# Start of a tiled attention pipeline: row statistics regrouped, the position network reordered, its table stored in halves from two queues

### What is the reference?

```python
def _L0_cond_ref(x, mask, g_norm, Wq, Wkv, q_scale, k_scale, null_kv, null_attn_bias, w0, b0, g0, w1, b1, g1, w2, b2, Wout, g_out):
    def rel_pos_bias(n, w0, b0, g0, w1, b1, g1, w2, b2, dtype):
        pos = jnp.arange(-n + 1, n, dtype=dtype)[:, None]
        h = jax.nn.silu(ln(pos @ w0 + b0, g0))
        h = jax.nn.silu(ln(h @ w1 + b1, g1))
        h = h @ w2 + b2
        i = jnp.arange(n)
        return jnp.transpose(h[i[:, None] - i[None, :] + n - 1], (2, 0, 1))
    xn = ln(x, g_norm)
    q = (xn @ Wq).reshape(b, n, HEADS, DIM_HEAD).transpose(0, 2, 1, 3)   # HEADS 16, DIM_HEAD 64
    k, v = jnp.split(xn @ Wkv, 2, axis=-1)
    ... # null key and value in front, q and k normalised and scaled
    sim = jnp.einsum('bhid,bjd->bhij', q, k) * SCALE + attn_bias   # rel_pos_bias and the null bias
    ... # causal and key masks
    out = jnp.einsum('bhij,bjd->bhid', jax.nn.softmax(sim, axis=-1), v)
    return ln(out.transpose(0, 2, 1, 3).reshape(b, n, HEADS * DIM_HEAD) @ Wout, g_out)

x = x + _L0_attn_ref(_L0_cond_ref(x, ...), Wq, Wk, Wv, Wo, decay_logit, out_scale)
x = x + _L0_ffn_ref(_L0_cond2_ref(x, ...), W1, b1, W2, b2)
```

### What was edited?

The groups of row statistics become (0, 2), (2, 4), (4, 8), (8, 12), (12, 16): tiles 0 and 1 are taken together at the start. VectorE's `row_stats` of groups 2 to 4 move from the end of a step to the place before the normalisation of queries and keys, group 1 stands behind the values of step -1; GpSimd's `norm_rows` move from the ends of steps to the place before the subtraction of the row maxima, and `late_constants` to behind the first `mask_bias`. The position network's last layers are taken before the first and second bank of the first projection instead of the second and third, with the engines' set-up work reordered to match. The relative table's store is made in two halves of eight heads, one issued from SyncE, one from ScalarE behind the first square. The lower part of the output weights is made in two halves, and the folded value weights' split moves from step 0 to steps 1 and 2.

```diff
     return (bank[3 + 2 * r], 0) if c == LAST_PAIR else (bank[2 - r], c * NK)
-X_GROUPS = ((0, 1), (1, 2), (2, 4), (4, 8), (8, 12), (12, NT))
+X_GROUPS = ((0, 2), (2, 4), (4, 8), (8, 12), (12, NT))
...
 block = ctx.enter_context(nc.Block())
+
+def store_ladder(e, n):
+    heads = slice(n * H // 2, (n + 1) * H // 2)
+    ladder = relT[heads, S - 1:2 * S - 1]
+    ladder = bass.AP(tensor=ladder.tensor, offset=ladder.offset, ap=[ladder.ap[0], [-1, S], [1, S]])
+    e.dma_start(rel_dram.ap()[heads, :, :], ladder).then_inc(sems['st_rel'], 16)
...
     e.wait_ge(sems['v_lin'], 1)
-    ladder = relT[:, S - 1:2 * S - 1]
-    ladder = bass.AP(tensor=ladder.tensor, offset=ladder.offset, ap=[ladder.ap[0], [-1, S], [1, S]])
-    e.dma_start(rel_dram.ap(), ladder).then_inc(sems['st_rel'], 16)
-    e.wait_ge(sems['st_rel'], 16 * 1)
+    store_ladder(e, 0)
+    e.wait_ge(sems['st_rel'], 16 * 2)
     by_pair = rel_dram.ap().rearrange('(c r) i j -> i c r j', r=2)
...
         e.wait_ge(sems['p_tables'], upto('p_tables'))
-        norm_rows(1)
         e.tensor_copy(bias[:, :, S:NK], nullb.rearrange('p (h o) -> p h o', o=1)).then_inc(sems['pc'], 1)
...
         row_constants()
-        late_constants()
...
         mask_bias(0)
+        norm_rows(1)
+        late_constants()
     after_keys = {0: first_bias}
...
+    before_exponents = {1: lambda: norm_rows(2), 2: lambda: norm_rows(3), 3: lambda: norm_rows(4)}
+
     def after_first_scores():
-        norm_rows(2)
         e.wait_ge(sems['t_fold'], 3)
...
     def mask_decay():
-        norm_rows(4)
         e.wait_ge(sems['a_decay'], 3)
...
     def after_second_scores():
-        norm_rows(3)
-        e.wait_ge(sems['v_lower'], 1)
+        e.wait_ge(sems['v_lower'], 2)
...
             split_unit(part[0])
+        at_step(before_exponents, i)
         if live(0):
...
             mask_bias(i + 1)
-    pipeline(e, body, {-2: after_norm0, -1: after_first_projection, 0: after_first_scores, 1: after_second_scores, 2: mask_decay, 3: lambda: norm_rows(5)})
+    pipeline(e, body, {-2: after_norm0, -1: after_first_projection, 0: after_first_scores, 1: after_second_scores, 2: mask_decay})
     e.wait_ge(sems['st_zero'], 16 * ZPARTS)
...
-    def before_first_squares():
+    def after_first_xn():
         e.wait_ge(sems['ld_qkv'], 16 * 2)
         qkv_upper(2)
+    after_xn = {-1: after_first_xn}
+
+    def before_first_squares():
         e.wait_ge(sems['ld_q2'], 16 * 1)
         qkv_upper(1)
+        silu(1)
         qkv_upper(0)
-        silu(1)
+
+    def after_first_square():
+        e.wait_ge(sems['v_lin'], 1)
+        store_ladder(e, 1)
+        e.activation(warm[:, 1:2], half[:, 0:1], ACT.Exp).then_inc(sems['a_warm'], 1)
+    after_keys_square = {-1: after_first_square}
...
         e.wait_ge(sems['a_tables'], upto('a_tables'))
-    before_squares = {-1: before_first_squares, 0: wvo_upper, NT: lambda: x_upper(1)}
-
-    def warm_exp():
-        e.activation(warm[:, 1:2], half[:, 0:1], ACT.Exp).then_inc(sems['a_warm'], 1)
+    before_squares = {-1: before_first_squares, 1: wvo_upper, NT: lambda: x_upper(1)}
...
             e.activation(xn[:, :], at_tile(xs, i + 1), ACT.Identity, bias=at_col(nbx, i + 1), scale=at_col(rsx, i + 1)).then_inc(sems['xn'], 1)
+        at_step(after_xn, i)
         if live(0):
...
                 e.activation(sq[:, QH * c:QH * c + n, :], bank[1 + c][:, 0:n * DH].rearrange('p (h d) -> p h d', d=DH), ACT.Square).then_inc(sems['sq'], 1)
+                if m == 0:
+                    at_step(after_keys_square, i)
                 if m == 1 and live(-2):
...
-    pipeline(e, body, {-1: lambda: [wout_upper(), warm_exp()], 0: decay_exp, 1: decay_log, 2: lambda: [decay_power(), wt_upper()], NT - 1: first_x, NT: lambda: router_exp(0), NT + 1: lambda: x_upper(2)})
+    pipeline(e, body, {-1: wout_upper, 0: decay_exp, 1: decay_log, 2: lambda: [decay_power(), wt_upper()], NT - 1: first_x, NT: lambda: router_exp(0), NT + 1: lambda: x_upper(2)})
     e.wait_ge(sems['x1'], due(NT))
...
         e.wait_ge(sems['v_null'], upto('v_null'))
+        for k in range(KD):
+            e.tensor_tensor(col(GOS + k), col(GO + k), col(OSC), ALU.mult).then_inc(sems['vc'], 1)
+            e.wait_ge(sems['vc'], upto('vc'))
+        position_stats(1)
+        lower_qkv(2)
+        position_scale(1)
     after_xn = {-1: after_first_xn}
...
     def before_first_sums():
-        lower_qkv(2)
-        position_stats(1)
         lower_qkv(1)
-        position_scale(1)
         lower_qkv(0)
+        bias_table()
...
         e.wait_ge(sems['v_null'], upto('v_null'))
-    before_second_sums = {-1: bias_table}
+    before_second_sums = {}
...
         e.wait_ge(sems['v_fold'], upto('v_fold'))
+
+    def fold_keys():
         e.wait_ge(sems['t_fold'], 2)
...
-    def wout_lower():
+    def wout_lower(n):
         e.wait_ge(sems['a_wouth'], 1)
-        e.tensor_tensor(wout_l[:, :, :], raw_out[:, :, :], wout_h[:, :, :].bitcast(F32), ALU.subtract).then_inc(sems['v_lower'], 1)
+        part = slice(n * HP // 2, (n + 1) * HP // 2)
+        e.tensor_tensor(wout_l[:, part, :], raw_out[:, part, :], wout_h[:, part, :].bitcast(F32), ALU.subtract).then_inc(sems['v_lower'], 1)
         e.wait_ge(sems['v_lower'], upto('v_lower'))
...
     def fold_vo():
-        for k in range(KD):
-            e.tensor_tensor(col(GOS + k), col(GO + k), col(OSC), ALU.mult).then_inc(sems['vc'], 1)
-            e.wait_ge(sems['vc'], upto('vc'))
         e.wait_ge(sems['t_fold'], 3)
...
         e.wait_ge(sems['v_lower'], upto('v_lower'))
-    before_sums = {-1: before_first_sums, 0: lambda: [fold_vo(), wvo_lower()], 1: decay_sum, 2: decay_rate, 3: wt_lower, NT: lambda: x_lower(1), NT + 1: lambda: router_places(0)}
+    before_sums = {-1: before_first_sums, 0: fold_vo, 1: decay_sum, 2: lambda: [wvo_lower(), decay_rate()], 3: wt_lower, NT: lambda: x_lower(1), NT + 1: lambda: router_places(0)}
     before_lower = {LAST_I: lambda: x_lower(2)}
-    before_norms = {-1: fold_qk}
+    before_norms = {-1: fold_qk, 0: lambda: row_stats(2), 1: lambda: row_stats(3), 2: lambda: row_stats(4)}
+    after_v = {-1: lambda: [wout_lower(0), row_stats(1), fold_keys()], 0: lambda: wout_lower(1)}
...
         t0, t1 = X_GROUPS[n]
-        e.wait_ge(sems[('ld_x0', 'ld_x0', 'ld_x1', 'ld_x2', 'ld_x2', 'ld_x2')[n]], 16 * 1)
+        e.wait_ge(sems[('ld_x0', 'ld_x1', 'ld_x2', 'ld_x2', 'ld_x2')[n]], 16 * 1)
         for t in range(t0, t1):
...
             last.then_inc(sems['v'], 1)
-        if isinstance(i, int) and FIRST_I < i < FIRST_I + len(X_GROUPS):
-            row_stats(i - FIRST_I)
+        at_step(after_v, i)
...
-    pipeline(e, body, {-2: after_first_stats, -1: lambda: wout_lower(), NT - 1: lambda: x_lower(0), NT: after_values})
+    pipeline(e, body, {-2: after_first_stats, NT - 1: lambda: x_lower(0), NT: after_values})
     e.wait_ge(sems['x1'], due(NT))
...
     def first_banks(m):
+        if m == 0:
+            hidden_transpose(1)
         if m == 1:
-            hidden_transpose(1)
-        if m == 2:
             hidden_project(1)
...
         e.wait_ge(sems['v_lower'], 2)
+
+    def after_third_scores():
+        e.wait_ge(sems['v_lower'], 3)
...
         e.wait_ge(sems['ld_late'], 16 * 2)
-        e.wait_ge(sems['v_lower'], 3)
+        e.wait_ge(sems['v_lower'], 4)
         for t in range(NT):
...
     before_values = {NT - 1: first_x, NT: lambda: logits(0)}
-    pipeline(e, body, {-1: after_first_projection, 0: after_first_scores, 1: after_second_scores, NT: lambda: logits(1)})
+    pipeline(e, body, {-1: after_first_projection, 0: after_first_scores, 1: after_second_scores, 2: after_third_scores, NT: lambda: logits(1)})
     e.wait_ge(sems['x1'], due(NT))
```

### What does the profiler show before the change?

The page is one execution under the profiler, slowest core; times in us unless marked ns, Lnnn a source line. Parts: engine busy times, 40 slices in busy tenths (PEclk is TensorE's granted clock), DMA queues, the critical chain, the costliest instruction groups (busy, mean ns, idle before and its releaser), DMA issues.

```text
span 548.1 us, 11720 instructions
## 1 busy us (share of the span) xinstructions
PE 466.8 (85%) x3977; PEld 409.2 (75%) x3977; DVE 338.3 (62%) x832; ACT 258.4 (47%) x512; POOL 276.9 (51%) x302
## 2 busy tenths in 40 slices
PE   4844877779999999999998937689999669999997
PEld 1633765668888888888887726579999549898986
DVE  4845657748888888888756247157766434444522
ACT  4314535446666666666652203136665324444442
POOL 3566756768797979798823727500000434334100
PEclk9956779979999999999998968779999969999999
DMA  8460100731919190010101212254573312212111
GB/s 257 112 161 0 31 1 2 246 109 44 313 41 313 40 314 29 0 29 2 30 2 39 105 40 86 88 181 149 188 232 109 95 42 68 66 51 85 31 39 38
DMA packets 51646, 52.16 MB, mean 95 GB/s; under 512 B 6676, under 2 KB 49046, under 8 KB 51608
## 3 DMA queue, kind: packets, MB, share of 16 engines
q1 hardware_dynamic: 47988, 42.98, 24.7%
q0 software_dynamic: 3072, 8.39, 4.8%
q10 hardware_dynamic: 548, 0.28, 0.2%
HBM read 22.03 MB, written 29.62 MB: 94 GB/s over the span
## 4 chain that ended last, share of the span: by engine, by line
PE 42%; POOL 15%; DVE 15%; issue 14%; ACT 6%; another core or an unknown queue 5%; DMA 2%; SPq 1%; DVEq 0%; POOLq 0%; ACTq 0%
PE bank L330 7%; PE bank L331 6%; PE bank L332 6%; PE bank L335 4%; PE bank L336 4%; POOL sim L589 3%; PE bank L1686 3%; POOL pr L575 3%; DVE den L1063 3%; POOL rn L594 2%; DVE qn L1057 2%; ACT oT_h L736 2%; PE bank L1423 1%; POOL wu_l L562 1%
## 5 line engine op out<-in xcount | busy, mean ns | idle before, releaser
L612 POOL DMA_INDIRECT yg<-slot_y,yrow x32 | 34.3, 1071 | 123.3 <-DMA slot_y<-yb 78.6
L594 POOL TENSOR_TENSOR rn<-sc,half 128x6 f32<-128x6 f32 (+1 forms) x48 | 60.3, 1276 | 11.9 <-DVE sc L1038 11.0
L1279 DVE TENSOR_TENSOR hl<-hw,hh 128x512 fp32r<-128x512 f32 x32 | 22.2, 693 | 57.5 <-ACT hw L860 50.1
L858 ACT ACTIVATE hh<-bank,late 128x512 fp32r<-128x512 f32 x32 | 22.0, 689 | 53.9 <-PE bank L1686 36.3
L330 PE MATMUL bank<-wqkv_h,xnT_h 128*128 128x384 f32 x96 | 38.8, 404 | 7.0 <-DVE sim L1024 4.2
L603 POOL DMA_INDIRECT slot_x<-xs,posi x32 | 31.7, 990 | 21.4 <-DVE posi L1141 12.3
L589 POOL TENSOR_TENSOR sim<-sim,mx 128x1040 f32<-128x1040 f32 x16 | 30.9, 1934 | 17.5 <-DVE mx L1027 17.5
L575 POOL TENSOR_TENSOR pr<-pe,rden 128x1024 f32<-128x1024 f32 x16 | 30.5, 1904 | 14.9 <-DVE rden L1066 14.2
L335 PE MATMUL bank<-wout_h,oT_h 128*128 128x256 f32 x128 | 33.3, 298 | 3.7 <-DVE oT_l L1049 3.3
L1035 DVE TENSOR_REDUCE ss<-sq 128x6 f32<-128x384 f32 (+1 forms) x48 | 25.3, 528 | 17.3 <-ACT sq L723 17.0
L558 POOL TENSOR_TENSOR biasm<-bias,mneg 128x1040 f32<-128x1040 f32 x16 | 35.7, 2232 | 0.1
(11 more groups left out here) (310 smaller groups left out, 1551.3 us busy)
## 6 DMA issues: line engine op xcount, KB each, us to landing
slot_x<-zrow SPq DMA_DIRECT2D x4, 4352.0 KB, 14.4
xq<-slot_x SPq DMA_DIRECT2D x40, 128.0 KB, 2.1
slot_y<-yb SPq DMA_DIRECT2D x20, 256.0 KB, 2.4
fstage<-in_f_W SPq DMA_DIRECT2D x4, 512.0 KB, 4.3
out<-p_all SPq DMA_DIRECT2D x8, 256.0 KB, 2.1
xs<-in_x SPq DMA_DIRECT2D x1, 1536.0 KB, 8.1
raw_out<-in_c_Wout SPq DMA_DIRECT2D x1, 1024.0 KB, 8.5
stage<-in_m_wgate SPq DMA_DIRECT2D x8, 128.0 KB
```

Source lines behind the costliest of these rows:

```text
L594: e.tensor_tensor(rn[:, lo:hi], sc[:, lo:hi], half[:, lo:hi], ALU.pow).then_inc(sems['rn'], 1)
L612: e.indirect_dma_start(out=yg[:, g % 2, r, t, :], out_offset=None, in_=ydram.ap()[:, :], in_offset=bass.IndirectOffsetOnAxis(ap=yrow[:, g ...
```

### How long did it take before?

| what | before |
|---|---|
| median of 3 runs | 547.79 us (547.68 to 547.97) |
| profiled execution, its own time | 549.86 us |
| its span in the trace | 548.1 us |
| mean granted TensorE clock | 0.925 |
| PE busy | 466.8 us (85%) |
| DVE, ACT, POOL busy | 338.3, 258.4, 276.9 us (62%, 47%, 51%) |
| store of the relative table (256 KB), issue to landing | 5.4 us, issued at 18.96 us |
| the three loads of `bias`, issue to landing | 3.9 to 4.0 us, issued at 24.34, 25.0 and 25.7 us |

### Did it help?

The kernel now needs 2.8% less time.

The changed kernel took 532.62 us (median of 8 runs, 531.33 to 533.7) beside 547.69 us for the kernel before on the same chip (median of 8, 547.5 to 549.84): a ratio of 0.9719, 95% interval 0.9703 to 0.9735. Run again in a second session it gave 532.36 beside 548.8 us, a ratio of 0.9708 (0.9686 to 0.973). It is faster by 15 to 16 us; forecast were 21.

The account below looks back on a forecast made before the run. TensorE was taken to bound the full pipeline, 15.00 us busy of 15.00. Three terms of 7 us each at its start sum to 21 us, so 547.8 becomes 527 us, range 519 to 537.

Parts of the forecast that it names:

- steps 2 to 4: Pipeline start: GpSimd no longer waits for row statistics; 2 us, 1 us and 4 us by step, together 7 us.
- steps 0 and 1: Pipeline start: column products and value weights' split leave, tile 2's normalisation finds its statistics ready; together 7 us.
- The bias of tile 0: Pipeline start: tile 0's sum of bias and mask starts at 27 us instead of 34.05; 7 us.
- The way to the other side: ScalarE's second store and table load, VectorE's earlier statistics lengthen every early step over 5 us: 552 us; slower 0.04.

### Why was the prediction right, and what it mis-sized?

**Main cause.** The kernel became 15 to 16 us faster because of the row statistics of the input. Put alone on the kernel before, their new groups and places took it from 548.8 to 529.31 us, 19.5 us less; everything else of the change without them gave 544.37 us, 4.4 us less. Before, GpSimd met the statistics of four tiles at the head of a step, ahead of the probabilities, and VectorE took them last in the step before. Between 30 and 130 us GpSimd waited 11.7 us for them, and TensorE 14.6 us for keys behind a late normalisation and 5.0 us for probabilities. In the changed kernel these waits are gone but for 0.4 us. The granted clock over that stretch is 0.92 and 0.89 in two traces instead of 0.80, part of it because more of the full pipeline falls into the stretch. What a wait cost behind it shows in single rows: the eight transposes of the probabilities took 1.97 us behind a wait of 4.05 us, at the half clock, and 1.09 us behind one of 0.40 us. The forecast named this mechanism, and its direction and range held. It gave the statistics only half of its 21 us, though (the 7 us of steps 2 to 4 and half of those of steps 0 and 1); the runs give them nearly all. Grouping and places were changed together in every run, so their shares are not known.

**The bias of tile 0 (said: 7 us).** The step that was wrong: that tile 0's sum of bias and mask would start at 27 us instead of 34.05, since the table is ready 3 us sooner and its store is made in halves. Ready sooner it was, by 3.1 us, but the sum started at 31.25 us, 2.8 us sooner than before. The store in halves of eight heads took 8.2 us instead of 5.4, which ate the 3 us; with the store whole again the sum stood at 28.76 us, and with the halves divided by positions at 27.39, as forecast. The 27 us have no price for the division in them. The rest of the miss is in the last of the table's three loads, which landed after 5.5 us where it took 4.0 before. It took 4.5 to 5.5 us in the six traces with the statistics moved and 4.0 us in the two without; why is not known. Also, the constants moved behind the sum were worth nothing at this place once the statistics had moved: with the statistics alone and the constants where they were, GpSimd was through with them at 27.35 us and the sum started at 31.26 as well. The constants now lie between the sum and the subtraction of the maxima, which started at 37.30 while the maxima had been ready at 36.19.

**Steps 0 and 1 (said: 7 us).** The wait of 5.58 us for tile 2's statistics is gone and the column products cost 0.48 instead of 2.11 us, as said, but tiles 1 and 2 gained only 2.2 and 2.6 us beyond tile 0. One part is the order of the work: the value weights' split went from step 0 to steps 1 and 2. Step 0 now lasts 11.9 us where it takes 14.0 with the statistics alone, but steps 1 and 2 last 15.3 and 16.2 us instead of 13.8 and 15.2, so that over the three the moved work gains nothing (43.4 us against 43.0). That the split is the reason is argued, not tried by itself.

**Steps 2 to 4 (said: 2, 1 and 4 us).** Too small: they gained 2.7, 2.3 and 7.0 us, and step 5 another 0.7. For step 4 the forecast has 4 us, about the 4.05 us that TensorE stood for the probabilities in step 2. But step 4 is the first of the rolled loop, where the tile's number is a register, and there `x_groups_for` makes the normalisation wait for all groups, whatever the tile. In the kernel before, the last group (tiles 12 to 15) was taken at the end of step 3, at 110.94 us. So the normalisation of tile 5, whose own statistics had been there since 72.94 us, stood 7.12 us for tiles 12 to 15; behind it stood the keys, and TensorE 5.01 us before it could go on to the scores. Those it ran at the half clock (2.01 us, 1.16 in the step before). From the timelines of GpSimd, ScalarE and TensorE before:

```profile
72.94 0.20 POOL L510 TENSOR_TENSOR nbx<-nmx,rsx 128x4 f32<-128x4 f32 x1
...
110.94 0.20 POOL L510 TENSOR_TENSOR nbx<-nmx,rsx 128x4 f32<-128x4 f32 x1
...
111.41 0.60 ACT L688 ACTIVATE xn<-xs,nbx,rsx 128x256 f32 x1 [7.12 <-POOL nbx L510]
...
112.41 0.66 PE L1380 MATMUL bank<-ident,xn 128*128 128x128 f32 x2 [5.01 <-ACT kh L691]
...
114.02 2.01 PE L1398 MATMUL bank<-kh,qT 64*64 64x65 f32 x64
```

In the changed kernel the loop waits for all groups as well, but the last is ready at 85.89 us, ahead of step 4. A reading of the waits that ends before the loop begins does not show this one, the costliest single step of the start.

**The sum.** Up to tile 2 the pipeline gained 7.6 us where 14 were said, behind it 12.7 where 7 were said. It came out 20.3 us ahead in one trace of the changed kernel and 19.2 in another (tile 15's bias sum at 242.33 and 243.42 us instead of 262.65), near the 21 because two errors of 6 us cancel: that is luck. Of these 19 to 20 us the medians show 15 to 16. The forecast had it that nothing behind the start changes but its own start. The part behind tile 15's bias sum, with no change in its code, took 284.3 and 285.8 us in two traces of the changed kernel, 285.4 in the kernel before, 287.4 with the statistics alone and 287.8 with the statistics put back. Stretches of it run at very different clocks: one of 20 us was granted 0.90 in one trace of the changed kernel and 0.66 in the other. But over the whole part the granted clock was 0.92 or 0.93 in all of these, 0.93 both for 284.3 and for 287.8 us, so it does not account for the lengths. Where the other 4 to 5 us went stays open.

Open too is why the rest of the change, worth 4.4 us alone, costs 3 us beside the statistics (532.36 against 529.31 us). By the medians the store in halves covers all of it, as with the store whole the kernel took 528.06 us. By the traces there is little to cover: tile 15's sum stands at 242.33 and 243.42 us against 241.96 with the statistics alone. One reason why the gains do not add is seen. Both parts shorten what GpSimd does ahead of tile 0's sum, which starts 2.8 us sooner with the statistics alone, 4.5 us with the rest alone and 2.8 us with both: once that work is short, the sum waits for the table.

**The way to the other side (said: 552 us, if every early step grew by over 5 us).** What was feared was a second store and the exponential's table load between ScalarE's first two squares, and the statistics ahead of VectorE's norms. The first two steps of the pipeline got no longer. The moved statistics delayed queries and keys by part of their 1.9 us, visible as TensorE's wait for them of 5.1 us instead of 1.4 between 30 and 130 us. Both stayed far below the gain.

### What carries over to other kernels?

Statistics that are needed only some steps later should be taken early enough, and their consumer should take them up behind the step's critical work, not ahead of it. Here VectorE takes them more than a step earlier, and GpSimd behind the step's probabilities instead of ahead of the next step's: nearly the same instructions, moved and grouped anew, were worth 19.5 us. A rolled loop whose wait cannot name the tile waits for the last group of all, so the last group must be done before the loop begins. When the waits of a pipeline's start are read for such a change, read them to the step at which the period is steady. Before a transfer is cut in two, look at which dimension is cut: along positions it cost nothing, along its sixteen rows it made the store half as long again. And a part of a change that is measured only with the rest can hide a loss, here 4.3 us.

### What did the runs show of the hardware?

- A 256 KB store from 16 partitions landed in 5.4 us; in one us of its middle the 16 DMA engines were busy to 0.53 on average, at 74 GB/s. The same bytes as two stores from 8 partitions each ran in that us at 0.24 and 40 GB/s on two queues, and at 0.23 and 38 GB/s on one, and took 8.2 us. Two stores from 16 partitions each, on two queues, ran at 0.61 and 76 GB/s and landed in 5.0 and 5.3 us. The Trainium skill, DMA: Bandwidth & Descriptors, section "Why a DMA increments its semaphore by 16 and not by 1", gives the rule: the number of engines is the largest up to 16 that divides the slowest dimension of both sides, and they are the lowest-numbered, so that two transfers with eight rows share the same eight. The four measured rates agree with it; the profile's mean share does not name the engines.
- The same two products of 128x1 columns on VectorE took 2.11 us beside a GpSimd operation on two tiles in SBUF (1.93 us, started 39.06 us), and 0.48 us where the change puts them. Before, one of the two took 0.15 us and the other 1.92; with the statistics alone it was the same again, the 1.92 us (from 36.28 us) lying beside the same GpSimd operation (1.93 us from 36.26) and ending with it. The Trainium skill, GPSIMD Engine Reference, section "Specifications", notes that GpSimd shares its SBUF interfaces with VectorE, with contention for VectorE's instructions with two SBUF inputs; these rows agree.
